# Gathers released by TensorE's steps, mixes by groups of four carried into the next pass, and quarter 0 ahead of image pair 2

## The diff under test

It has four parts. GpSimd calls `keep_pace` ahead of each gather: from quarter 2 on, gather i of a quarter waits for a finished convolution step of TensorE, 16 steps being spread over 36 gathers, with a lead of 22 gathers; in quarters 0 and 1 some gathers wait for stages of the start. The mixes of four steps run as one block (`mix_group`) at steps 2, 6, 10 and 14, the last block of a pass in step 2 of the next one; the shifted tokens go to another bank, and the hosted work, the output turn and the token turns move to later steps. Quarter 0's values are turned and convolved ahead of pair 2's offsets, with the filter rows, weights and scales re-ordered on VectorE and ScalarE to match, and six spare matmuls stand before pass 0. The layer norm of pair 2 moves from VectorE to ScalarE (sums and squares by `accum_out`), and the filters 0 to 7 are loaded ahead of the stores of pair 2's table.

```diff
+LEAD = 22
+WARM_AGAIN = 6
-HOSTED_AT = ((3, 4, 5), (11, 12, 13))
-ODD_TOKENS_AT, LAGS_AT, TOKENS_AT = 3, 5, 10
+HOSTED_AT = ((5, 6, 7), (12, 13, 14))
+MIX_AT, PASS_AT, ODD_TOKENS_AT, LAGS_AT, TOKENS_AT = 2, 6, 8, 10, 15
 # SP queue
-            for b2 in range(2):
-                for cy in range(2):
-                    store_image(sp, 1, b2, cy)
             sp.wait_ge(f_rows_stored, 16)
+            sp.wait_ge(pixels_squared, 1)
             load_filters(range(8))
+            for b2 in range(2):
+                for cy in range(2):
+                    store_image(sp, 1, b2, cy)
 # GpSimd
+            def keep_pace(q, i):
+                step, last = (STEPS * (q - 1) + STEPS * (m - LEAD) // (BLK * TAPS) for m in (i, i - 1))
+                if q >= 2 and (step != last or i == 0):
+                    pool.wait_ge(conv_done[step % 2], step // 2 + 1)
+                if q == 0 and i == TAPS:
+                    pool.wait_ge(off_turned, 2)
+                if q == 0 and i in (20, 25, 30):
+                    pool.wait_ge(mats_summed, (i - 15) // 5 * 2 + 2)
+                if q == 1 and i == 4:
+                    pool.wait_ge(n_turned, 8)
+                if q == 1 and i == 20:
+                    pool.wait_ge(off_turned, 2 * BP)
...
                         for tap in range(TAPS):
+                            keep_pace(q, TAPS * k + tap)
 # VectorE
-            filter_rows()
             masks(0)
             weights(0)
+            pixel_means()
+            filter_rows()
             weigh(0, 0, 0)
-            normalise_pixels(1, (0, 1))
+            pixel_scales()
             weigh(0, 0, 1)
+            inverse_roots()
+            main_weights()
+            weigh(0, 1, 0)
             positions(1)
             weights(1)
-            inverse_roots()
-            main_weights()
+            spectrum_scales()
+            weigh(0, 1, 1)
             offsets(1, 0)
             offsets(1, 1)
-            weigh(0, 1, 0)
             finish(0, 0)
-            weigh(0, 1, 1)
-            spectrum_scales()
...
 # ScalarE
+            def square_pixels():
+                act.wait_ge(pixels_meant, 1)
+                for g, (jq, p, b2) in enumerate(groups):
+                    last = act.activation(squared[:, C * g:C * g + C], x_tok[:, NJ + jq, p, b2, :], ACT.Square,
+                                          bias=stat[:, 1, g:g + 1], accum_out=stat[:, 2, g:g + 1])
+                last.then_inc(pixels_squared, 1)
...
-            copy_pixels(1)
+            copy_and_sum_pixels()
+            square_pixels()
...
 # TensorE, ahead of the passes
+            turn_values(0)
+            turn_weights()
+            for b2 in range(2):
+                turn_normalised(1, b2)
+            pe.wait_ge(w_copied, 1)
+            convolve_values(0)
+            turn_convolved(0)
+            for b2 in range(2):
+                convolve_offsets(1, b2)
+            for b2 in range(2):
+                turn_offsets(1, b2)
...
+            turn_values(1)
+            convolve_values(1)
+            turn_convolved(1)
             pe.wait_ge(f_scale_done, 1)
             turn_tokens(0)
+            keep_warm(WARM_AGAIN, 1)
 # TensorE, in step k of pass n
-                    if k >= GROUP:
-                        mix(k - GROUP)
...
+                    if k % GROUP == MIX_AT and n + k // GROUP:
+                        mix_group(*divmod(N_GROUPS * n + k // GROUP - 1, N_GROUPS))
-                    if n and k == 1:
+                    if n and k == PASS_AT:
                         turn_pass(n - 1)
...
-                for k in range(K - GROUP, K):
-                    mix(k)
+            mix_group(NQ - 1, N_GROUPS - 1)
             turn_pass(NQ - 1)
```

More of the change, by code:

```diff
@@ L186, in metaformer_kernel @@
         conv_copied = [sem(f"conv_copied{i}") for i in range(2)]
+        pixels_meant, pixels_squared, pixels_scaled = sem("pixels_meant"), sem("pixels_squared"), sem("pixels_scaled")
         early_ready = sem("early_ready")
@@ L346, in normalise_pixels, with pixel_means, pixel_scales @@
                 last.then_inc(n_ready, 1)
+            def pixel_means():
+                dve.wait_ge(x_copied, 4)
+                dve.tensor_scalar(stat[:, 1, :], stat[:, 0, :], -1.0 / C, None, ALU.mult).then_inc(pixels_meant, 1)
+            def pixel_scales():
+                dve.wait_ge(pixels_squared, 1)
+                link(dve.tensor_scalar(stat[:, 3, :], stat[:, 2, :], 1.0 / C, LN1_EPS, ALU.mult, ALU.add))
+                rsqrt(stat[:, 4, :], stat[:, 3, :], stat[:, 5, :])
+                dve.tensor_tensor(stat[:, 0, :], stat[:, 1, :], stat[:, 4, :], ALU.mult).then_inc(pixels_scaled, 1)
             def offsets(bp, b2):
@@ L533, in _ @@
                                      ).then_inc(f_scale_done, 1)
[L534 to L537, removed]
             dve.wait_ge(n_turned, 8)
@@ L542, in _ @@
             finish(0, 1)
-            masks(1)
+            dve.wait_ge(f_scale_done, 1)
+            dve.wait_ge(mats_ready, 2 * BRANCHES)
+            for s in range(4):
+                scale_mixing(s)
+            weigh(1, 0, 0)
+            weigh(1, 0, 1)
             positions(2)
             weights(2)
-            weigh(1, 0, 0)
-            weigh(1, 0, 1)
+            masks(1)
             for q in range(1, NQ):
@@ L584, in copy_pixels, with copy_and_sum_pixels, scale_pixels @@
                              bank[jj][:]).then_inc(x_copied, 1)
+            groups = [(jq, p, b2) for jq in range(NJ) for p in range(2) for b2 in range(2)]
+            def copy_and_sum_pixels():
+                for g, (jq, p, b2) in enumerate(groups):
+                    if g % 8 == 0:
+                        act.wait_ge(x_turned, 2 + g // 8 + 1)
+                    last = act.activation(x_tok[:, NJ + jq, p, b2, :], bank[g // 8][:, C * (g % 8):C * (g % 8) + C], ACT.Identity,
+                                          accum_out=stat[:, 0, g:g + 1])
+                    if g % 8 == 7:
+                        last.then_inc(x_copied, 1)
+            def square_pixels():
+                act.wait_ge(pixels_meant, 1)
+                for g, (jq, p, b2) in enumerate(groups):
+                    last = act.activation(squared[:, C * g:C * g + C], x_tok[:, NJ + jq, p, b2, :], ACT.Square,
+                                          bias=stat[:, 1, g:g + 1], accum_out=stat[:, 2, g:g + 1])
+                last.then_inc(pixels_squared, 1)
+            def scale_pixels():
+                act.wait_ge(pixels_scaled, 1)
+                for g, (jq, p, b2) in enumerate(groups):
+                    last = act.activation(n_tok[:, 2 * NJ - 1 - jq, b2, 1 - p, :], x_tok[:, NJ + jq, p, b2, :], ACT.Identity,
+                                          bias=stat[:, 0, g:g + 1], scale=stat[:, 4, g:g + 1])
+                last.then_inc(n_ready, 1)
             copy_pixels(0)
@@ L630, in _ @@
                 act.copy(mu[:, 3 - r].rearrange("d i e -> d (i e)"), bank[6][:, 0:3 * C]).then_inc(mu_ready, 1)
[L632 to L638, removed]
+            scale_pixels()
             def copy_values(r):
@@ L661, in _ @@
             copy_values(0)
+            act.wait_ge(w_turned, 1)
+            act.copy(w_main[:, 0:4, :], bank[1][:, 0:4 * C].rearrange("k (t o) -> k t o", t=4))
+            act.copy(w_main[0:C, 4, :], bank[1][0:C, 4 * C:5 * C]).then_inc(w_copied, 1)
+            lay_out_normalised(1, 0)
             copy_convolved(0)
+            lay_out_normalised(1, 1)
             exp_y(0)
-            exp_masks(1)
+            lay_out_offsets(1, 0)
+            lay_out_offsets(1, 1)
             copy_values(1)
@@ L667, in _ @@
             exp_y(1)
+            exp_masks(1)
             act.wait_ge(uT_zeroed, 1)
@@ L680, in copy_products, with copy_mixed @@
                              conv_ps[b2][rows].rearrange("c (k a) -> c k a", k=GROUP)).then_inc(conv_copied[b2], 1)
+            def copy_mixed(n):
+                act.wait_ge(group_mixed, N_GROUPS * (n + 1))
+                act.copy(mixed[:], acc_ps[n % 2][:, 0:2 * P].rearrange("e (b a) -> e b a", b=2)).then_inc(mixed_copied, 1)
             def store_pass(n):
@@ L695, in copy_stepped @@
                 act.wait_ge(u_stepped, n + 1)
-                stepped = conv_ps[1][:, 0:4 * C].rearrange("s (h b c) -> s h b c", h=2, b=2)
+                stepped = val_ps[0][:, 0:4 * C].rearrange("s (h b c) -> s h b c", h=2, b=2)
                 act.copy(u16[:, n, :, :, 2], stepped).then_inc(u_shifted, 1)
@@ L706, in _ @@
                         copy_tokens(2 * n + 1)
-                    if n and k == 1:
+                    if n and k == MIX_AT:
+                        copy_mixed(n - 1)
+                    if n and k == PASS_AT:
                         store_pass(n - 1)
@@ L720, in _ @@
                         copy_tokens(2 * n + 2)
-                act.wait_ge(group_mixed, N_GROUPS * (n + 1))
-                act.copy(mixed[:], acc_ps[n % 2][:, 0:2 * P].rearrange("e (b a) -> e b a", b=2)).then_inc(mixed_copied, 1)
```

(52 more changed lines are left out.)

## The computation

```python
x = x + conv_ref(ln_c(x), ...)           # offsets, mask, gather, bilinear, einsum, BN, SiLU
t = to_tokens(x)
t = t + ffn_ref(ln_t(t), ...)
# ffn_ref: for 4 branches on the first T, T/2, T/4, T/8 tokens:
#   U+[t,k] = causal convolution of u with filter k (16 filters); U- the same with alternating signs
#   out = sum_k s_k (U+[k] @ M+[k] + U-[k] @ M-[k]) + sum_{i<3} shift(u, i) @ Mu[i]
#   the branches are summed with softmax weights
```

## The kernel as it stood

| | before |
|---|---|
| median of 3 runs | 702.71 us (692.97 to 703.6) |
| profiled execution | 696.13 us, span 694.1 us |
| mean granted TensorE clock | 0.801 |
| PE busy | 469.5 us (68%), 3010 matmuls |
| DVE busy | 315.0 us (45%) |
| POOL busy | 294.9 us (42%) |
| PEld (weight loads) | 243.7 us (35%) |
| ACT busy | 213.5 us (31%) |
| gathers (POOL, 288) | 292.2 us busy, 1015 ns each |
| chain that ended last | PE 49%, another core or an unknown queue 26%, ACT 10%, issue 8%, DVE 5% |

### Profiler output for the unedited kernel

How to read it: one execution, slowest core, us unless ns; L and a number is a source line. 1 busy time by engine, 2 the same in 40 slices (tenths; PEclk the granted TensorE clock), 3 DMA queues, 4 the chain that set the end, 5 groups by cost and what they waited for, 6 DMA issues and landing times.

```text
span 694.1 us, 7878 instructions
## 1 busy us (share of the span) xinstructions
PE 469.5 (68%) x3010; PEld 243.7 (35%) x3010; DVE 315.0 (45%) x769; ACT 213.5 (31%) x437; POOL 294.9 (42%) x295
## 2 busy tenths in 40 slices
PE   5963638335605484859566993976167749999997
PEld 3532103232403341424233541544045315554443
DVE  6559400799900740574703581079134805723000
ACT  1231001114203240525133331353144325553333
POOL 1267770463773577056704564327745630000000
PEclk9986655556756796779969996999577959999999
DMA  8833950921331233023302232113322210000000
GB/s 155 160 88 108 304 191 6 310 70 38 95 103 41 73 99 107 0 73 89 106 16 68 69 85 60 39 43 95 98 64 81 87 58 1 9 1 0 9 1 9
DMA packets 43629, 53.94 MB, mean 78 GB/s; under 512 B 24536, under 2 KB 34014, under 8 KB 43593
## 3 DMA queue, kind: packets, MB, share of 16 engines
q0 software_dynamic: 13824, 37.77, 18.4%
q1 hardware_dynamic: 23745, 13.42, 7.6%
q10 hardware_dynamic: 6024, 2.26, 1.5%
HBM read 50.12 MB, written 3.30 MB: 77 GB/s over the span
## 4 chain that ended last, share of the span: by engine, by line
PE 49%; another core or an unknown queue 26%; ACT 10%; issue 8%; DVE 5%; DMA 1%; SPq 0%; ACTq 0%; DVEq 0%
PE bank L927 19%; PE bank L953 9%; ACT u_conv L679 7%; PE bank L787 4%; PE bank L856 3%; PE bank L936 3%; PE bank L846 2%; PE bank L973 1%; PE bank L817 1%; PE bank L768 1%; DVE G L458 1%; DMA filt<-in_L_ffn_phi_dram 1%; ACT vT L643 1%; PE bank L759 1%
## 5 line engine op out<-in xcount | busy, mean ns | idle before, releaser
L276 POOL DMA_INDIRECT G<-corner_table,idx x288 | 292.2, 1015 | 268.1 <-DVE V L462 136.8
L927 PE MATMUL bank<-filt,u 128*128 128x512 f16 (+1 forms) x960 | 207.3, 358 | 39.2 <-ACT u_conv L679 27.4
L679 ACT COPY u_conv<-bank 64x512 f32<-64x512 f32 x256 | 148.6, 580 | 249.3 <-remote 147.4
L927 PEld LDWEIGHTS bank<-filt,u 128*128 128x128 f16 x960 | 89.8, 100 | 146.9 <-issue 46.3
L953 PE MATMUL bank<-u_conv,mixw 128*64 128x256 f32 (+1 forms) x640 | 93.6, 405 | 34.4 <-ACT u_conv L679 31.0
L462 DVE TENSOR_TENSOR V<-G 128x576 f32<-128x576 f32 x32 | 24.3, 758 | 156.1 <-PE bank L847 127.4
L458 DVE TENSOR_TENSOR G<-G,bank 128x2304 f32<-128x2304 f32 x32 | 81.5, 2547 | 0.1
L936 PE MATMUL bank<-filt,u 64*128 64x256 f16 x168 | 31.2, 297 | 65.9 <-ACT u_conv L679 51.3
L953 PEld LDWEIGHTS bank<-u_conv,mixw 128*64 128x64 f32 x640 | 43.7, 160 | 64.8 <-issue 63.8
L787 PE MATMUL bank<-filt,w_off 64*32 64x512 f32 x144 | 35.6, 790 | 20.1 <-issue 19.8
L459 DVE TENSOR_TENSOR G<-G 128x1152 f32<-128x1152 f32 x32 | 43.4, 1358 | 1.1
(11 more groups left out here) (166 smaller groups left out, 388.0 us busy)
## 6 DMA issues: line engine op xcount, KB each, us to landing
filt<-filter_rows SPq DMA_DIRECT2D x16, 514.0 KB, 4.8
G<-corner_table,idx POOLq DMA_INDIRECT x288
corner_table<-n_uT SPq DMA_DIRECT2D x12, 128.0 KB, 3.3
mixw<-in_x_dram SPq DMA_DIRECT2D x2, 512.0 KB, 6.3
filt<-in_L_ffn_M_phi_plus_dram SPq DMA_DIRECT2D x4, 256.0 KB
out_dram<-o_sb ACTq DMA_DIRECT2D x8, 128.0 KB
filt<-n_L_ffn_M_phi_minus_dram ACTq DMA_DIRECT2D x2, 256.0 KB
corner_table<-n_uT ACTq DMA_DIRECT2D x4, 128.0 KB, 4.7
```

What stands on the lines that cost most here:

```text
L276: pool.indirect_dma_start(G[:, k, tap, :], None, corners[bp], bass.IndirectOffsetOnAxis(ap=idx[:, q % 2, k, tap:tap + 1], axis=0)).then_in ...
L679: act.copy(u_conv[C * par:C * par + C, g % 2, :, b2, p, :], conv_ps[b2][rows].rearrange("c (k a) -> c k a", k=GROUP)).then_inc(conv_copied ...
L927: last = pe.matmul(out_of[b2][:, :, a0:P], u16[:, NJ * bp + j2, hl, b2, par:par + 2].rearrange("s w c -> s (w c)"), filt_h[:, ks, par, par ...
```

## Forecast, written ahead of the run

It took TensorE's 159 us idle in the six passes beside gathers, ended last by ScalarE's starved copies, as the main loss; 702.7 - 75 - 15 - 10 + 10 gave about 613 us, range 550 to 690 us.

## Measured

The changed kernel takes 618.69 us (median of 10 runs, 613.12 to 622.01) against 696.9 us (10 runs, 689.72 to 703.6): ratio 0.89, 95% interval 0.8855 to 0.8946, so faster by 78 us.

The account below looks back on a forecast made before the run.

Parts of the forecast that it names:

- The stall and its source: Passes beside gathers: ScalarE's copy out of PSUM is starved by unbroken gather trains, not missing data; 131.1 us in 24 waits.
- Pieces of two or three gathers: Gather trains cut into pieces released by finished convolution steps; about 1.25 us a gather remains, so stalls shorten, not vanish.
- Half of the 159 idle microseconds, -75 us: TensorE in the six passes beside gathers: half of its 159 us idle goes, -75 us, better clock included.
- The strongest way to the other side: Short pieces each stall their step's copy 3 us, 288 us over 96 steps; gathers can't run ahead; about 760 us; slower 0.11.
- The start, -15 us: Ahead of the passes: quarter 0's values first and layer norm on ScalarE start the passes some 15 us earlier.
- The mixes, -10 us: Pass ends: carrying mixes into the next pass removes waits for the last copies, 31.0 us in five waits; -10 us.
- The new costs, +10 us: ScalarE's 16-fold small activations and the later hosted values add 10 us.

## Looking back

### Why the prediction was right, and which of its terms were not

**The outcome.** 613 us was forecast, with 550 to 690; 618.69 us was measured. The main cause is the pacing: added alone to the kernel before, it took the time from 690.98 to 622.46 us, and taken alone out of the change it left 734.93 us. So it is worth 69 us in the kernel before and some 116 us in the changed one: the terms of the forecast do not simply add up. The forecast also started from 702.7 us, where the median of ten runs is 696.9: the saving was forecast as 90 us and measured as 78.

**The stall and its source (the gathers right, ScalarE wrong).** The prediction held that ScalarE's copies of the convolution results are starved by unbroken trains of gathers, not held by missing data. The gathers cause the waits: with those of six of the eight quarters left out, the kernel took 539.4 us and no copy wait in the passes lacked a releaser; before there were 147.4 us of them in 26 pieces, and with the pacing alone 27.1 us in 10. What counts is the gathers' issue or the number of their rows, not their bytes: with a quarter of the numbers in each row the kernel took 697.25 us against 688.76.

But ScalarE itself was not held. By the semaphore records in the trace of the kernel before, each of the 26 waits ends with the increment by which TensorE reports a finished convolution step, and the copy starts 0.02 to 0.08 us behind it. At 340 us the step's last matmul ends at 339.9 us by the profile's model; its increment comes at 351.04 us and the copy starts at 351.06. So TensorE's step, or the report of it, comes late, and the list names no releaser because no matmul ends near that time in the model. Fetches of instructions do not explain it: in 21 of the 25 waits over 1.5 us no packet of the instruction queues (q8 and q14) is under way. By what path GpSimd's gathers hold back TensorE's steps stays open; no run here shows it.

The Trainium skill's page "SBUF — State Buffer" (section "Who interferes with whom") says, of SBUF's ports, that "DMA never contends with a compute engine". The run with a quarter of the bytes agrees as far as bytes go (697.25 us against 688.76); whether the 156 us that the gathers cost have to do with those ports, no run here shows. The Trainium skill's page "DMA: Bandwidth & Descriptors" (section "Queues, rings and completion order") has each DMA engine turn between its queues after every packet. No run here shows that turning; with fewer bytes the gathers' queue took 9.0% of the DMA engines in place of 18.4% and nothing got faster, which shows that its share of those engines is not what counts.

**Pieces of two or three gathers (smaller than they came out).** The prediction had the change cut the trains into pieces of two or three. Releases come at that grain, but the changed kernel's trace shows 38 trains in quarters 2 to 7, 5.7 gathers long on average and up to 14, against 15 before, 14.4 long on average and up to 36 (a break counted from 0.5 us of idle). How long a train is matters: with releases of nine gathers, at the same mean place in the pass, the kernel before took 649.01 us, against 622.46 with releases of two or three. The stalls came back shorter and did not vanish, as the prediction had it: the copy's longest wait went from 15.6 to 7.4 us.

**Half of the 159 idle microseconds, -75 us (right in size, by a guess).** The pacing alone saved 69 us (64 to 75 by its interval); in the change TensorE's idle time in passes 0 to 5 went from 159 to 87 us. That half of it would go was worked out from no row, so that it came out near half is luck. The clock had little of it: it is 1.2 GHz or 2.4 GHz in a stretch, its mean over passes 0 to 6 rose from 0.82 to 0.88, yet TensorE's busy time there fell only from 327.76 to 320.71 us.

**The strongest way to the other side (did not happen).** It had every short piece stall the copy of its own step by 3 us, 288 us in all. With the pacing alone only 10 copy waits in seven passes lacked a releaser, 2.7 us each; in the change 14 did, 3.6 us each. Its other half, that paced gathers can't run ahead, is seen and costs less than it had: VectorE waits 63.4 us for gathered rows in the change.

**The start, -15 us (right in size, its cause not shown).** The prediction put it down to quarter 0's values coming first and to the layer norm on ScalarE. Pass 0 starts 12.4 us earlier. The offset convolutions of both pairs, ahead of the passes, lost 20.1 us between their matmuls before and lose none after; the groups of before and of after:

```profile
L787 PE MATMUL bank<-filt,w_off 64*32 64x512 f32 x144 | 35.6, 790 | 20.1 <-issue 19.8 <-ACT filt L599 0.3
```

```profile
L852 PE MATMUL bank<-filt,w_off 64*32 64x512 f32 x144 | 21.4, 780 | 0.0
```

That is 34 us of TensorE's time (20.1 idle, and 14.2 busy). New waits take some of it back: the convolutions of the gathered values lose 17.2 us between their matmuls in place of 8.2, over half of it beside a train of 20 gathers from 64.8 to 91.1 us, and ScalarE's two copies of pair 2's offsets wait 7.35 and 13.14 us, beside a train from 93.9 to 114.3 us. Whether the ties of the first two quarters or the new order of the work bring the 12.4 us was not tried.

**The mixes, -10 us (wrong in sign).** The prediction took the 31.0 us for which the mixes waited at the passes' ends as a saving of 10. With the mixes put back to one per step the changed kernel took 608.42 us, faster than the change by about 7 us (1 to 13). The 31.0 us were nearly all the stall of the gathers, which the pacing had taken off already: with the gathers left out of the kernel before there was no such wait, with the pacing alone it was 10.8 us, and in the changed kernel with the mixes put back 1.8 us. So there was little to gain, and in the change the convolution waits for the copies of its own banks for 26.6 us in place of 9.7; that this is because no mix stands between its steps is my reading.

**The new costs, +10 us (not seen apart).** The measured terms, 69 of pacing, 12 of the start and -7 of the mixes, sum to 74 of the 78 us; no cost of the small activations or of the later hosted steps stands out of that. That sum holds for one order of taking the change apart, since the pacing is worth more in the changed kernel. ScalarE is busy 14.4 us longer (213.5 to 227.9 us), 10.9 of it in the first 74 us; whether that delays anything was not tried. So the forecast total came out 5.7 us off in part by luck: it started 5.8 us too high, and two terms, -10 and +10, were misplaced and cancelled.

### What to carry to other kernels

Where gathers of one engine run in unbroken trains, look for waits of other engines that end just behind the train and name no releaser; then leave the gathers out once, to see what they cost (156 us here), before any of their work is made cheaper. Releasing them two or three at a time by TensorE's own steps gave back 46% of that cost without touching a byte. A wait without a releaser does not tell which engine is late: look at the semaphore that ends it. And before a wait is given a price of its own (here 31.0 us at the passes' ends), ask whether the same stall makes it; gathering the mixes into blocks to get rid of it cost about 7 us.

### What the runs showed of the hardware

In a train a gather of 128 rows takes 0.95 us on GpSimd (the median) and the next follows 0.30 us later, whether a row has 1 KB or 256 bytes. While such trains run, TensorE's reports of finished steps, and with them ScalarE's copies, come late, the copies by up to 15.6 us. Of the 25 copy waits over 1.5 us without a releaser in the kernel before, 12 end 1.4 to 3.2 us behind a train's end and 13 while a train still runs. TensorE's matmuls are spaced out too: in the kernel before, beside the 45 gathers from 44.9 to 103.3 us, those of the offset convolution ran one by one, every 2.8 us from 93.9 to 105.1 us, and waited for nothing that the profile shows:

```profile
96.68 1.01 PE L787 MATMUL bank<-filt,w_off 64*32 64x512 f32 x1 [1.79 <-issue]
99.48 1.01 PE L787 MATMUL bank<-filt,w_off 64*32 64x512 f32 x1 [1.79 <-issue]
```

VectorE's short dependent instructions kept their pace during the stall at 338 us of the kernel before (0.16 us each):

```profile
338.13 0.16 DVE L298 SCALAR_TENSOR_TENSOR st<-st 128x2 f32<-128x2 f32 x1
338.33 0.16 DVE L296 SCALAR_TENSOR_TENSOR st<-st 128x2 f32<-128x2 f32 x1
338.49 0.94 POOL L276 DMA_INDIRECT G<-corner_table,idx  x1 [0.30 <-issue]
```

They did not always: beside the 45 gathers of the start, instructions of the same lines stood up to 1.17 us apart.

```profile
79.15 0.24 DVE L296 SCALAR_TENSOR_TENSOR roots<-roots 128x80 f32<-128x80 f32 x1 [0.47 <-issue]
80.56 0.24 DVE L297 TENSOR_TENSOR roots<-roots 128x80 f32<-128x80 f32 x1 [1.17 <-DVE roots L296]
```

So a train does not reach every engine at once, and what it holds in TensorE and VectorE is still to be found.
